# First half of the queries first, and a prologue in order of need, in a latent-attention and feed-forward block

### What does this kernel compute?

```python
mod = (silu(c) @ wmod).reshape(2, 6, 1, 128); sa, ca, ga, sb, cb, gb = mod[:, 0], ..., mod[:, 5]
h = layernorm(x) * (1 + ca) + sa                    # x: 2 x 1024 x 128
q, k, v = split(h @ c_attn_w.T + c_attn_b)          # 16 heads of 8
q_lat, k_lat, v_lat = q @ q2l_w.T + q2l_b, k @ kv2l_w.T + kv2l_b, v @ kv2l_w.T + kv2l_b   # 32 latents
q_lat, k_lat = rope(q_lat), rope(k_lat)
att = softmax(causal((q_lat @ wqk_w.T + wqk_b) @ k_lat.T / sqrt(32)))
y = merge_heads((att @ v_lat) @ l2o_w.T + l2o_b)
x = x + gate(ga) * (y @ cproj_w.T + cproj_b)
h = layernorm(x) * (1 + cb) + sb
w = sigmoid(top 512 of the 1024 scores h @ w_router, per batch)     # other tokens pass through
x = x + gate(gb) * (h + w * (gelu(h @ W1 + b1) @ W2 + b2))           # F = 512
```

### What was edited?

HALVES becomes [0, 1]: the first half of the queries (4 steps) comes before the second (8 steps). The prologue makes blocks 0 and 1, projects and stages unit 0's first half, then its second, and makes blocks 2 and 3 after that. Only the first half's maxima of unit 0 come before its steps; the others, the rows of the gates, and part of the preparation of unit 1 are placed in unit 0's steps. The first half's first rope step is fused with the eviction on VectorE; unit 0's second half and the gate arithmetic go to GpSimd. For later units, the keys' first half is loaded before the second is staged, and the maxima of unit v run from step 4 of unit v - 1 to step 1 of unit v. In the last unit the third block's output, norm and router come in steps 8 to 11, and the tail is in another order. The two extra rows replace zero-padded 128-row operands with 98 rows, so that a copy of padding is not made.

```diff
-HALVES = [1, 0]
+HALVES = [0, 1]
-         for ph, q in enumerate(HALVES) for part in range(q, -1, -1) for i in range(4 * q, 4 * q + 4)
+         for ph, q in enumerate(HALVES) for part in range(q + 1) for i in range(4 * q, 4 * q + 4)
-ORDER = [0, 1, 3, 2]
+ORDER = [0, 1, 2, 3]
-        (NU - 1, 6): [("f2", 0)], (NU - 1, 8): [("f2", 1)], (NU - 1, 11): [("weights", 0)]}
-TAIL = [("yT", 2), ("norm", 1), ("x1", 2), ("rank", 0), ("yT", 3), ("z", 2), ("x1", 3), ("z", 3),
-        ("zT", 2), ("router", 2), ("zT", 3), ("fin", 0), ("fin", 1), ("router", 3), ("f1", 2), ("compare", 1),
-        ("gelu", 2), ("f1", 3), ("f2", 2), ("gelu", 3), ("weights", 1), ("f2", 3), ("rank", 1), ("fin", 2),
-        ("fin", 3)]
+        (NU - 1, 6): [("f2", 0)], (NU - 1, 7): [("f2", 1)], (NU - 1, 8): [("yT", 2)], (NU - 1, 9): [("x1", 2)],
+        (NU - 1, 10): [("z", 2), ("weights", 0)], (NU - 1, 11): [("zT", 2), ("router", 2)]}
+TAIL = [("norm", 1), ("rank", 0), ("yT", 3), ("x1", 3), ("f1", 2), ("z", 3), ("fin", 0), ("fin", 1), ("zT", 3),
+        ("router", 3), ("gelu", 2), ("f2", 2), ("compare", 1), ("f1", 3), ("gelu", 3), ("weights", 1), ("f2", 3),
+        ("rank", 1), ("fin", 2), ("fin", 3)]
+EARLY_PROJ = [0, 1, 4, 5, 2, 3, 6, 7]
+PREP_1 = [(0, 0, "proj", 6), (0, 1, "proj", 7), (2, 0, "wqk", 1)]
+ROPE_AT = by_step([(0, (1, 1))], [(3, (0, 0)), (4, (0, 1)), (6, (1, 0)), (8, (1, 1))])
+KH_AT = by_step([(2, 1)], [(7, 0), (10, 1)])
+KL_AT = by_step([(2, 1)], [(8, 0), (10, 1)])
+MAX_AT = {0: (0, 2), 1: (3, 13), **{v: (NC * (v - 1) + 4, NC * v + 1) for v in range(2, NU)}}
+MODULATION = {3: [("rows", 0, 0), ("rows", 1, 0)], 4: [("rows", 2, 0)], 5: [("wo", 0, 0)]}
+PRE = [("proj", n, 1) for n in EARLY_PROJ[:4]] + [("max", m, 0) for m in range(NM_END[0])] + \
+    [("turn", 0, 0), ("wqk", 0, 1), ("proj", 2, 1), ("proj", 3, 1)]
...
@@ sync: the DMA queue @@
-            for b in range(B):
-                sp.wait_ge(qkH_done, 4 * (b + 1))
-                sp.wait_ge(qkL_done, 4 * (b + 1))
-                if b == 0:
-                    load_s8(0)
-                sp.dma_start(scratch[:, :, b * T:(b + 1) * T], ...).then_inc(q8_out[b], 16)
...
-            stage(0, 0, 1)
-            stage(0, 1, 1)
-            sp.wait_ge(q8_out[0], 16)
-            sp.wait_ge(proj_mm, 8)
-            load_s8(1)
-            load_first_queries(0, 1)
-            load_keys(0, 1)
-            stage(0, 0, 0)
-            stage(0, 1, 0)
-            load_first_queries(0, 0)
-            load_keys(0, 0)
+            for half in HALVES:
+                load_first_s8(half)
+                store_q8(half)
+            for half in HALVES:
+                stage(0, 0, half)
+                stage(0, 1, half)
+                load_first_queries(half)
+                load_keys(0, half)
+            for i in range(2, QD):
+                store_q8(i)
...
             for u in range(1, NU):
-                for half in HALVES:
-                    stage(u, 0, half)
+                stage(u, 0, 0)
+                if u == 1:
+                    stage(u, 1, 0)
+                    load_keys(u, 0)
+                stage(u, 0, 1)
                 if u + 1 < NU:
                     load_s8(u + 1)
-                for half in HALVES:
-                    stage(u, 1, half)
-                for half in HALVES:
-                    if u == 1:
-                        load_first_queries(u, half)
-                    load_keys(u, half)
+                if u > 1:
+                    stage(u, 1, 0)
+                    load_keys(u, 0)
+                stage(u, 1, 1)
+                load_keys(u, 1)
...
@@ tensor: the prologue @@
+            transposes(0)
+            modulation()
+            transposes(1)
+            project_block(0)
+            project_block(1)
             pe.wait_ge(wsplit_done, 4)
+            for n in EARLY_PROJ[:6]:
+                project(0, n)
+            map_q(0, 0)
+            for n in EARLY_PROJ[6:]:
+                project(0, n)
+            transposes(2)
+            transposes(3)
+            map_q(0, 1)
+            project_block(2)
+            project_block(3)
+            value_map()
+            for kind, n, u in PRE:
+                ...
```

More of the change, by code:

```diff
@@ new lines, with by_step @@
+SHIFT = {2: 1}
+PREP = [(2, 0, "proj", 0), (2, 1, "proj", 1), (3, 0, "proj", 2), (3, 1, "proj", 3), (5, 0, "wqk", 0), (5, 1, "proj", 4),
+        (6, 0, "proj", 5), (6, 1, "wqk", 1), (7, 0, "proj", 6), (7, 1, "proj", 7)]
+PREP_1 = [(0, 0, "proj", 6), (0, 1, "proj", 7), (2, 0, "wqk", 1)]
+JOBS = {}
+for _u in range(1, NU):
+    for _c, _p, _kind, _n in PREP_1 if _u == 1 else PREP:
+        JOBS[(0 if _u == 1 else NC * (_u - 2) + SHIFT.get(_u, 0)) + _c, _p] = (_kind, _n, _u)
+def by_step(first, later):
+    at = {}
+    for u in range(1, NU):
+        for c, what in first if u == 1 else later:
+            at.setdefault((0 if u == 1 else NC * (u - 2) + SHIFT.get(u, 0)) + c, []).append((u, what))
+    return at
@@ new lines, with plan, act_cost @@
+COPY_STEP = [(LAST[ph] + LAG + 1) % NC for ph in range(2)]
+MODULATION = {3: [("rows", 0, 0), ("rows", 1, 0)], 4: [("rows", 2, 0)], 5: [("wo", 0, 0)]}
+def plan():
+    def act_cost(g):
+        t, c = divmod(g, NC)
+        return (G * CHUNKS[c][4] + STEP_COST + COPY_COST * (c in COPY_STEP) + HIGH_COST * len(KH_AT.get(g, ())) +
+                JOB_COST * sum((g, p) in JOBS for p in range(2)) + LATE_COST * len(LATE.get((t, c), ())))
+    maxes, turns = {}, {}
+    for v, (first, last) in MAX_AT.items():
+        items = list(range(NM_END[0] if v == 0 else 0, NM))
+        cost = [max_width(i, part) * n + MAX_COST for _, i, part, _, n in MAXES]
+        act = [act_cost(g) for g in range(first, last + 1)]
+        at, total = 0, sum(cost[m] for m in items)
+        for g in range(first, last + 1):
+            while items and (g == last or at + cost[items[0]] / 2 < total * sum(act[:g - first + 1]) / sum(act)):
+                m = items.pop(0)
+                at += cost[m]
+                maxes.setdefault(g, []).append(("max", m, v))
+                if m + 1 in NM_END:
+                    turns.setdefault(g + 1, []).append(("turn", NM_END.index(m + 1), v))
+    steps = []
+    for g in range(NC * NU):
+        t, c = divmod(g, NC)
+        mine, order = list(maxes.get(g, ())), []
+        norm = [("norm", 1, t - 1)] if c == 3 and t else [("norm", 0, t)] if c == 7 else []
+        for left, rest in ((4, [("scores", 0, t)]), (3, [JOBS.get((g, 0))] + [("scores", 1, t)]),
+                           (2, turns.get(g, []) + MODULATION.get(g, []) + [("values", 0, t)]), (1, [JOBS.get((g, 1))] + norm)):
@@ L128, in plan @@
             mine = mine[share:]
-        if phases < 2 and (c == NC - 1 or m > NM_END[phases]):
-            order.append(("turn", phases))
-            phases += 1
         steps.append(order)
     return steps
[L138 to L142, removed]
+STEPS = plan()
+PRE = [("proj", n, 1) for n in EARLY_PROJ[:4]] + [("max", m, 0) for m in range(NM_END[0])] + \
+    [("turn", 0, 0), ("wqk", 0, 1), ("proj", 2, 1), ("proj", 3, 1)]
+BANKS = (4, 5, 7)
+BANK = {("proj", 0, 0): 0, ("proj", 1, 0): 1, ("proj", 4, 0): 2, ("proj", 5, 0): 3, ("proj", 2, 0): 5, ("proj", 3, 0): 7,
+        ("wqk", 0, 0): 4, ("proj", 6, 0): 0, ("proj", 7, 0): 1, ("wqk", 1, 0): 6}
+BANK.update({x: BANKS[n % 3] for n, x in enumerate(PRE + [y for order in STEPS for y in order
+                                                         if y[0] not in ("scores", "values")] + [("norm", 1, NU - 1)])})
+T_BANK, QK_BANK, V_BANK = (0, 1, 2, 3), ((2, 3), (5, 7), (5, 7), (0, 1)), (4, 6, 4, 6)
 def adaln_block(nc, d, out):
@@ L237, in adaln_block, with evicted, roped, rope_tile @@
         O = ps[:, 6, :]
[L239 to L250, removed]
-        def proj_count(u, n):
[L254 to L264, removed]
+        def proj_count(u, n):
+            return 8 * u + (EARLY_PROJ.index(n) if u < 2 else n) + 1
+        def evicted(u, n):
+            if u == 0 and PROJ[n][1] == 0:
+                return first_ev, EARLY_PROJ.index(n) + 1
+            return proj_ev, proj_count(u, n) - 4
+        def roped(u, a, half):
+            if u == 0 and half == 0:
+                return first_rope, a + 1
+            return rope_done, 4 * u + (2 * half + a if u < 2 else 2 * a + half) - 1
+        def rope_tile(u, a, half, rot):
+            if u == 0 and half == 1:
+                return ynat[:].rearrange("p t c -> p (t c)")[:, T * rot + 512 * (1 - a):T * rot + 512 * (1 - a) + 512]
+            n = 512 * (1 - a if u < 2 else half)
+            return rope[:, rot, n:n + 512]
         x_in = [sem(f"x_in{i}") for i in range(QD)]
@@ L506, in turned @@
                     act.wait_ge(row_in[half], 16 * v)
-                nc.scalar.copy(nmT[half], ps[0:8 * G, work(v - 1, "turn", ph), 0:128]).then_inc(nmT_done, 1)
+                nc.scalar.copy(nmT[half], ps[0:8 * G, BANK["turn", ph, v], 0:128]).then_inc(nmT_done, 1)
                 act.wait_ge(nmT_done, 2 * v + ph + 1)
```

(221 more changed lines are left out.)

407 lines of the change are left out of this document (172 added, 235 removed).

### What did one profiled run look like?

One profiled execution on the slowest core, in us unless ns is written; L12 is line 12 of the kernel. 1 busy time (PEld: TensorE's weight loads), 2 busy tenths in 40 slices (PEclk: granted clock), 3 DMA queues, 4 the chain that ended last, 5 costly groups with the idle time before them and its releaser, 6 DMA issues.

```text
span 480.0 us, 7033 instructions
## 1 busy us (share of the span) xinstructions
PE 400.8 (84%) x2354; PEld 232.4 (48%) x2354; DVE 310.7 (65%) x671; ACT 267.0 (56%) x398; POOL 196.3 (41%) x184
## 2 busy tenths in 40 slices
PE   0884097759999999999999999999799798897595
PEld 0641064435555555455555555555454454375355
DVE  6786178926775875785787587578467841713766
ACT  2354025337657666666865766666654657823370
POOL 8000063435456377566745637556302110116600
PEclk9995555958999999999999999999999979999588
DMA  8159993693476379178547637914830000000011
GB/s 277 71 167 382 258 263 92 224 269 100 132 243 156 132 199 262 68 195 256 146 131 241 158 131 199 262 69 128 256 81 1 1 3 1 1 1 0 1 44 46
DMA packets 25890, 67.80 MB, mean 141 GB/s; under 512 B 2272, under 2 KB 7040, under 8 KB 22624
## 3 DMA queue, kind: packets, MB, share of 16 engines
q1 hardware_dynamic: 23376, 56.25, 39.0%
q10 hardware_dynamic: 2480, 11.11, 8.9%
HBM read 34.84 MB, written 30.41 MB: 136 GB/s over the span
## 4 chain that ended last, share of the span: by engine, by line
PE 54%; DMA 15%; DVE 13%; ACT 6%; issue 5%; POOL 3%; SPq 2%; ACTq 1%; DVEq 0%
PE ps L1118 14%; DMA stack<-operands 12%; PE ps L1157 10%; PE ps L1143 9%; DVE pm L825 4%; PE ps L1104 4%; ACT probs L490 3%; PE ps L1216 3%; PE ps L1207 3%; PE ps L1098 2%; PE ps L1122 2%; POOL parts L637 2%; DMA xs<-in_x 1%; PE ps L1195 1%; DMA s<-stack 1%
## 5 line engine op out<-in xcount | busy, mean ns | idle before, releaser
L825 DVE TENSOR_REDUCE pm<-ps 128x1 f32<-128x512 f32 (+3 forms) x304 | 192.1, 659 | 92.1 <-PE ps L1122 69.9
L490 ACT ACTIVATE probs<-ps 128x1024 f32<-128x1024 f32 (+1 forms) x192 | 152.0, 811 | 80.6 <-PE ps L1143 80.0
L1118 PE MATMUL ps<-stack 96*128 96x512 f32 (+3 forms) x384 | 140.4, 414 | 30.6 <-DMA stack<-operands 21.3
L1143 PE MATMUL ps<-stack 128*128 128x512 f32 (+3 forms) x384 | 116.6, 389 | 2.4 <-ACT probs L490 2.0
L1118 PEld LDWEIGHTS ps<-stack 96*128 96x128 f32 x384 | 72.1, 203 | 94.9 <-issue 77.3
L628 POOL TENSOR_TENSOR rope<-rope,tables 128x512 f32<-128x512 f32 x56 | 71.0, 1277 | 99.7 <-ACT rope L466 99.7
L671 POOL TENSOR_SCALAR_AFFINE_SELECT probs<-probs 128x512 f32<-128x512 f32 x64 | 40.6, 635 | 150.4 <-ACT probs L490 150.4
L1157 PE MATMUL ps<-probs,vu 128*32 128x512 f32 (+3 forms) x768 | 82.4, 502 | 5.0 <-ACT oc L521 5.0
L1143 PEld LDWEIGHTS ps<-stack 128*128 128x128 f32 x384 | 68.1, 197 | 17.9 <-issue 8.5
L466 ACT ACTIVATE rope<-ps,consts 128x512 f32<-128x512 f32 x64 | 43.3, 686 | 32.7 <-PE ps L1098 32.4
L1122 PE MATMUL ps<-maskb,identb 128*128 128x128 bf16 (+2 forms) x176 | 47.6, 270 | 0.0
(11 more groups left out here) (134 smaller groups left out, 371.9 us busy)
## 6 DMA issues: line engine op xcount, KB each, us to landing
operands<-parts SPq DMA_DIRECT2D x32, 512.0 KB, 2.8
stack<-operands SPq DMA_DIRECT2D x20, 768.0 KB, 9.2
stack<-operands ACTq DMA_DIRECT2D x12, 768.0 KB, 7.6
operands<-parts SPq DMA_DIRECT2D x32, 256.0 KB, 3.3
s<-q_scratch SPq DMA_DIRECT2D x21, 256.0 KB, 4.4
q_scratch<-stack SPq DMA_DIRECT2D x2, 2048.0 KB, 9.5
xs<-in_x SPq DMA_DIRECT2D x4, 256.0 KB, 7.1
tables<-in_tables SPq DMA_DIRECT2D x1, 1024.0 KB, 10.2
```

Of the source, the lines that this page charges most:

```text
L490: nc.scalar.activation(probs[:, c % RING, 2 * pair:2 * pair + 2, 0:w], E[pair][:, :, 0:w], ACT.Exp).then_inc(exp_done, 1)
L825: nc.vector.tensor_reduce(pm[v % 2][:, i // 4, i % 4, j:j + heads, part], ps[:, work(t, "max", m), 0:heads * w].rearrange("p (j n) -> p j ...
L1118: ins = mm(bank[:, j, :], st[0:SR, 0, i // 4, j0 + j, 128 * (i % 4):128 * (i % 4) + 128], st[0:SR, 1, part, j0 + j, 0:w], start=True, stop ...
L1143: ins = mm(E[pair][:, n, 0:w], st[:, 1, k // 4, j, 128 * (k % 4):128 * (k % 4) + 128], st[:, 0, q, j, off:512], start=True, stop=True)
```

### How fast was the old version?

| what | value |
|---|---|
| median of 3 runs | 482.28 us (482.0 to 482.97) |
| the profiled execution | 481.89 us, its span 480.0 us |
| TensorE matmul busy | 400.8 us (84%) |
| VectorE busy | 310.7 us (65%) |
| ScalarE busy | 267.0 us (56%) |
| GpSimd busy | 196.3 us (41%) |
| mean granted TensorE clock | 0.911 |

### Faster or slower?

The edit cost 6.8% of the run time.

| | before | after |
|---|---|---|
| time, median (range, runs) | 482.14 us (479.68 to 482.97, 4) | 515.88 us (511.68 to 524.75, 4) |
| ratio to before | 1 | 1.068 (95%: 1.0597 to 1.0763) |
| span of the profiled execution | 480.0 us | 523.0 us |
| TensorE matmul busy | 400.8 us | 431.2 us |
| VectorE, ScalarE, GpSimd busy | 310.7, 267.0, 196.3 us | 298.6, 266.9, 204.3 us |

The changed kernel is slower by some 34 us.

A forecast was written before the change was run, and what follows sets the result against it. TensorE was taken to set the pace at 40 us per steady unit, unchanged; 482.3 less 20 (prologue) less 6 (tail) plus 4 (contention and slips) gave 460 us, 8 in 10 between 449 and 472.

The forecast's parts named there:

- This step: Steady units: TensorE, busy 38.28 of 40 us per four-head unit, sets the pace; no order removes work, period stays 40 us.
- The named way to slower: Units each waiting about 4 us for keys, unit 0's second half stalling another 15: about 490 us; slower 0.07.
- Prologue: Before unit 1: first scores near 64 us, 34 earlier; unit 0 near 60 us; unit 1 near 124, gaining 20 us.
- Tail: After the last values: third block's chain (about 4 us) moves into the last unit, f1 fills waits; 6 us net gain.

The follow-up runs named there:

- the first three experiments: Changed kernel, maxima from step 6: 511.65 us; kernel before, only the halves' order turned: 539.38 us; changed kernel, old late blocks and tail placement: 510.02 us.

### Why was the prediction wrong?

The change was forecast at 460 us, 22 us faster than before; it measured 515.9, 34 us slower (ratio 1.068, interval 1.0597 to 1.0763).

- **Main cause: the steady units became longer.** The forecast left a unit (four heads in 12 steps, four short ones for the first half of the queries and eight for the second) at 40 us, since no order removes TensorE's work. This step failed. Units 1 to 5 took 200.2 us before and 230.5 in the changed kernel's own profile. In a repeat of the same units (the run with only the old late placement put back) they took 226.0, 43.1 to 48.2 us each, and they are the largest part of the loss there: prologue and unit 0 won 7.4 us, units 1 to 5 lost 25.8, unit 6 won 3.1, last unit and tail lost 6.8, together the 22.1 us between the spans of 502.1 and 480.0 us.
- **The order suffices for a loss.** With the halves' order alone turned round in the old kernel, its steps adjusted only as the order needs, the time was 539.4 us against 485.7 (ratio 1.1136). There TensorE waited for the rotary step (rope) of operands, which had been placed beside long steps (26.3 us in five stops), which is not the wait of the changed kernel. The old order in the changed kernel was not tried, so it is not shown that nothing else in the change lengthens a unit.
- **How the order costs time in the changed kernel.** The four short steps now stand at the head of a unit. A unit's own maxima end in its step 1, and the small extra row of the queries made from them must arrive before step 4. It does not: TensorE stops there for 1.71 us in a good unit and 2.77 in a worse one, in which the clock was 0.50 from 288 to 296 us. Over units 1 to 5 of the repeat these stops are 8.8 us, and the mean clock was 0.95 against 1.00 before: 226 x 0.05 is 11 us, an estimate. Both together are some 20 of the 25.8 us; the rest is smaller waits and was not taken apart. Each stretch at the lower clock in these units came right after such a stop (those that ended at 148.44, 238.28 and 283.35 us), but after two others (194.96 and 331.13) the clock stayed at 1.00; why is open.
- **It is not one wait that could be moved away.** Maxima started two steps later: mean clock 0.97, but no unit under 43.6 us (511.7 us in all). Maxima ended two steps earlier: no wait for the row, but reductions crowded into eight steps (547.7 us). A third buffer for the keys changed nothing (521.6 us; ratio 1.0677), so the buffer's late release, my first theory, is not the cause. Maxima earlier with that buffer waited for keys that preparation had not delivered (538.0 us). With preparation earlier as well, three units came to 42.0 us at a clock of 1.00, not 40.0, but the whole still took 519.6 us, as other units were longer (52.6 and 47.6 us). Why the last 2 us remain (TensorE busy 39.28 of 42.06 us, 38.28 of 40 before) is not settled: about half is TensorE's idle time, half busy time.
- **The named way to slower** was units waiting some 4 us each for late keys and 15 us more in unit 0, about 490 us, with a chance of 0.07. By its own terms that sum is a little over 500 us (460 + 15 and 4 for each of seven or eight units). Its direction held: in the repeat a unit grew by 2.9 to 8.2 us. What waited was the row made from the maxima, not the keys, and the lower clock after it was not counted.
- **Prologue: forecast 20 us won, 5.6 measured** (unit 1 from 143.77 to 138.19 us; 136.36 in the repeat). The first scores came at 72.22, not 64: blocks 2 and 3 still stand ahead of the maxima in TensorE's list, which waited 6.69 us for their normalisation; the maxima began at 57.44, and from 58 us to the first scores the clock was 0.50. What maxima ahead of these blocks would win, no run shows. And unit 0 took 66.0 us, not 60: it holds a stop of 5.99 us for the transfer of unit 2's inputs, and its first half ran at a mean clock of 0.64.
- **Tail: forecast 6 us won, some 15 lost.** Last unit and tail took 87.8 us before, 102.8 with the new late placement (the run with maxima started two steps later) and 94.6 with the old one. Some 8 us are thus the third block's move into the last unit: the unit took 58.3 us to its last values with it, 52.3 without it and 45.7 before, and the tail after it was no shorter (43.5 against 42.1 before). The other 7 us come with the rest of the change and were not taken apart.

### What carries over to other kernels?

A busy share of 96% does not make a period a constant: it holds only while every operand arrives before its slot, and a new order of long and short steps changes all the slots. Before turning an order round, list for each wait when its data lands and when the new order asks for it, with the whole chain behind a small transfer (reduction, turn, copy, landing); short steps at the head of a period shorten every deadline behind them. And work moved from a tail into a unit that is already full lengthens the unit; it wins only if the tail becomes shorter by more, and here the tail did not.

### What was not expected of the hardware?

The extra row is small (a transfer of 16 KB), and yet TensorE went on only 4.25 us after its issue (192.47 to 196.72), with the DMA engines at a share of 0.72 between 192 and 197 us; in the six stops of units 1 to 6 it took 3.97 to 6.01 us. The Trainium skill, "DMA: Bandwidth & Descriptors", section "Issuing engines are not separate DMA queues", says that transfers issued by different engines run interleaved on the same 16 DMA engines; that fits this row, which is issued by ScalarE while SyncE's queue moves operands. The last unit's row found the DMA engines idle (a share of 0.01): TensorE came to it 4.47 us after its issue without a stop, so what a row takes alone is not known.

Which stop is followed by the lower clock differs between two executions of the same units. In unit 5 the stop was 1.43 us in the changed kernel's profile and 1.48 in the repeat; right after it the clock was 0.57 in the first (336 to 340 us) and 1.00 in the second. The changed kernel's four executions spread over 13 us with their mean clock (511.68 us at 0.893, 524.75 at 0.867). That the stops cause this spread is not shown: the kernel before spread over 3.3 us in its four, but over 10.3 us in the seven that ran beside the first three experiments.
